# Maxima rows by query halves in attention 1, and three of four weight chunks dequantised on GpSimd

### What does this kernel compute?

```python
# x, ctx: (16, 64, 512); layernorm over the last axis
x = x + tanh(g_xattn[0]) * L0_xattn(layernorm(x), ctx, ...)    # "attention 1"
x = x + tanh(g_ffn[0])   * L0_ffn(layernorm(x), ...)           # kernel + gated LoRA experts
x = x + tanh(g_xattn[1]) * L1_xattn(layernorm(x), ctx, ctx, ...)
x = x + tanh(g_ffn[1])   * L1_ffn(layernorm(x), qweights, scales, bias)

def L0_xattn(x, init, Wq, bq, Wk, bk, Wv, bv):
    q = einsum('dc,bct->btd', Wq, init) + bq
    k = einsum('dc,bct->bdt', Wk, init) + bk[None, :, None]
    attention = softmax(einsum('btd,bds->bts', q, k), axis=-1)
    v = einsum('oc,bct->bto', Wv, x) + bv
    return einsum('bts,bsc->bct', attention, v)

def L1_ffn(x, qweights, scales, bias):          # int8 weights, one scale for 64 of them
    w = (qweights.reshape(-1, 64) * scales).reshape(512, 512)
    return einsum('bsi,oi->bso', x, w) + bias
```

### What was edited?

- A maxima row is turned and copied in two halves of the queries (256 each). The first half of batch 1 is copied by ScalarE ahead of the first exponentials, the second half by VectorE. The transposed scores are issued chunk by chunk.
- The gated value weights (wv0_g) are made by GpSimd and not by ScalarE. The matmul with the mean (u) moves behind the first half of batch 1's transposed scores, VectorE subtracts it straight from the bank, and its copy by ScalarE and one keep_warm matmul go. VectorE's sums of the exponentials stand behind that subtraction.
- The scales are loaded ahead of bias_rows and pack_c. ScalarE casts three chunks instead of two, ahead of a_rows; GpSimd dequantises three instead of two, ahead of its second inverse root; VectorE dequantises one, and three small products move behind it. GpSimd's second low part moves ahead of the third inverse root.

```diff
 # sync
             sp.dma_start(q_words[:], a["q_words"]).then_inc(q_in, 16)
+            sp.dma_start(q_scale[:], a["q_scale"]).then_inc(scale_in, 16)
             sp.dma_start(bias_rows[:], a["bias_rows"]).then_inc(rows_in, 16)
             sp.dma_start(pack_c[:], a["pack_c"]).then_inc(pack_c_in, 16)
-            sp.dma_start(q_scale[:], a["q_scale"]).then_inc(scale_in, 16)
 # ScalarE
+            act.wait_ge(pack_b_in, 16)
+            A(tg[:], gates, ACT.Tanh).then_inc(tg_done, 1)
             query_whole(0)
             query_whole(1)
...
-            A(tg_rstd[:], tg[:, GX0:GX0 + 1], ACT.Copy, scale=rstd[0][:]).then_inc(tr_done, 1)
-            A(wv0_g[:], wv0_t, ACT.Copy, scale=tg_rstd[:]).then_inc(wv0_done, 1)
...
-            def shift_row(b):
+            def shift_row(b, h):
-                act.wait_ge(row_ready, b + 1)
-                A(qa[MAX_ROW:MAX_ROW + 1, b, :], bank[4 * b][0:1, :], ACT.Copy).then_inc(row_done, 1)
+                act.wait_ge(row_ready, 2 * b + h + 1)
+                A(qa[MAX_ROW:MAX_ROW + 1, b, HALF[h]], bank[4 * b + 2 * h][0:1, 0:T // 2], ACT.Copy).then_inc(row_done, 1)
...
-            act.wait_ge(u_ready, 1)
-            A(u_neg[:], bank[1][:, 0:P], ACT.Copy, scale=-1.0).then_inc(u_done, 1)
-            shift_row(0)
+            shift_row(0, 0)
+            shift_row(0, 1)
             act.wait_ge(v0_ready, 1)
             A(v0[:, :, :, 0:C], ...)
+            shift_row(1, 0)
             exponentials(0, 0, [both])
-            shift_row(1)
             exponentials(0, 1, [both])
...
+            for n, k in enumerate(W_ORDER[:3]):
+                A(q_f32[:, n, :], q8[:, k, :], ACT.Copy).then_inc(q_f32_done, 1)
             act.wait_ge(mix_ready, 1)
             A(a_rows[:], ...)
...
-            for k in (1, 2):
-                A(q_f32[:, k - 1, :], q8[:, k, :], ACT.Copy).then_inc(q_f32_done, 1)
...
             gated_bias(0, GF0)
-            gated_bias(1, GF1)
             A(zt[:], ...)
+            weight_high(W_ORDER[0])
...
-            for k in W_ORDER:
+            for k in W_ORDER[1:]:
                 weight_high(k)
+            gated_bias(1, GF1)
 # TensorE
-            keep_warm(1, 1)
+            max_row(0, 0)          # between natural(1, 0) and natural(1, 1)
+            max_row(0, 1)
             # v0 matmuls
+            max_row(1, 0)
             operands(0)
             transposed(0, 0)
-            max_row(1)
+            transposed(0, 1).then_inc(tr_ready, 1)
             pe.wait_ge(v0_done, 1)
+            transposed(0, 2)
+            max_row(1, 1)
+            transposed(0, 3).then_inc(tr_ready, 1)
             operands(1)
             transposed(1, 0)
+            transposed(1, 1).then_inc(tr_ready, 1)
+            pe.wait_ge(exp_done, 1)
+            mm(bank[1][:, 0:P], mean_var[0][:, 0:1].broadcast_to([P, P]), wv0_g[:], ...).then_inc(u_ready, 1)
+            transposed(1, 2)
+            transposed(1, 3).then_inc(tr_ready, 1)
 # VectorE
+            dve.wait_ge(row_ready, 4)
+            v.tensor_copy(qa[MAX_ROW:MAX_ROW + 1, 1, HALF[1]], bank[6][0:1, 0:T // 2]).then_inc(row_last_done, 1)
+            dve.wait_ge(u_ready, 1)
+            v.scalar_tensor_tensor(out=bv0_g[:], in0=bv0_row[:], scalar=tg[:, GX0:GX0 + 1], in1=bank[1][:, 0:P],
+                                   op0=ALU.mult, op1=ALU.subtract).then_inc(bv0_done, 1)
             sum_pair(0, 0, 1)
             sum_pair(0, 1, 2)
+            # gate_select, ahead of these sums before
             sum_all(0)
...
-            # wo1_g, bo_g, bq1_s
             # y0; wait for rstd_done[1]; rstd_g[1]
-            dequantise(0)
             dequantise(3)
+            # wo1_g, bo_g, bq1_s
 # GpSimd
             inverse_root(0)
+            g.tensor_scalar(wv0_g[:], wv0_t, rstd[0][:], tg[:, GX0:GX0 + 1], ALU.mult, ALU.mult).then_inc(wv0_done, 1)
             query_low(0)
...
-            inverse_root(1)
+            dequantise(0)
             dequantise(1)
             dequantise(2)
+            inverse_root(1)
             weight_low(0)
+            weight_low(1)
             inverse_root(2)
             pool.wait_ge(wq1_done, 1)
-            weight_low(1)
             weight_low(2)
             weight_low(3)
```

More of the change, by code:

```diff
@@ L134, in flamingo_pair @@
         shift_g = [sb(f"shift_g{i}", [P, 1]) for i in range(4)]
-        tg_rstd = sb("tg_rstd", [P, 1])
         m_sb = sb("m_sb", [P, V1C])
@@ L147, in flamingo_pair @@
         v0 = sb("v0", [P, KC, PB, C])
-        u_neg = sb("u_neg", [P, P])
         den = sb("den", [P, T // 2])
@@ L184, in flamingo_pair @@
         x3 = sb("x3", [P, T])
-        q_f32 = sb("q_f32", [P, 2, T])
+        q_f32 = sb("q_f32", [P, 3, T])
         w1 = sb("w1", [P, KC, T])
@@ L209, in flamingo_pair @@
         qb_hi0_done, qb_hi1_done = sem("qb_hi0_done"), sem("qb_hi1_done")
-        tr_done, u_ready = sem("tr_done"), sem("u_ready")
-        u_done, den_done, den_t_ready = sem("u_done"), sem("den_done"), sem("den_t_ready")
+        u_ready = sem("u_ready")
+        den_done, den_t_ready = sem("den_done"), sem("den_t_ready")
         cb_hi0_done, cb_hi1_done = sem("cb_hi0_done"), sem("cb_hi1_done")
@@ L219, in flamingo_pair @@
         rg_done = [sem(f"rg_done{i}") for i in range(4)]
-        nat_ready, max_done, row_ready, row_done = sem("nat_ready"), sem("max_done"), sem("row_ready"), sem("row_done")
+        nat_ready, max_done, row_ready = sem("nat_ready"), sem("max_done"), sem("row_ready")
+        row_done, row_last_done = sem("row_done"), sem("row_last_done")
         v0_ready, v0_done, tr_ready, exp_done = sem("v0_ready"), sem("v0_done"), sem("tr_ready"), sem("exp_done")
@@ L240, in flamingo_pair @@
         u1_ready = sem("u1_ready")
-        w1_made = [(w1_dve_done, 1), (w1_pool_done, 1), (w1_pool_done, 2), (w1_dve_done, 2)]
+        w1_made = [(w1_pool_done, 3), (w1_pool_done, 1), (w1_pool_done, 2), (w1_dve_done, 1)]
         w1_hi_done, w1_lo_done = sem("w1_hi_done"), sem("w1_lo_done")
@@ L314, in _ @@
               bias=qk_bias[:]).then_inc(qa_done, 1)
+            act.wait_ge(pack_b_in, 16)
+            A(tg[:], gates, ACT.Tanh).then_inc(tg_done, 1)
             query_whole(0)
             query_whole(1)
[L317 to L320, removed]
-            A(tg_rstd[:], tg[:, GX0:GX0 + 1], ACT.Copy, scale=rstd[0][:]).then_inc(tr_done, 1)
-            act.wait_ge(tr_done, 1)
-            A(wv0_g[:], wv0_t, ACT.Copy, scale=tg_rstd[:]).then_inc(wv0_done, 1)
             act.wait_ge(qa_done, 2)
             A(qb[0:C, 0, :], qa[0:C, 0, :].bitcast(F32), ACT.Copy).then_inc(qb_hi0_done, 1)
-            def shift_row(b):
-                act.wait_ge(row_ready, b + 1)
-                A(qa[MAX_ROW:MAX_ROW + 1, b, :], bank[4 * b][0:1, :], ACT.Copy).then_inc(row_done, 1)
+            def shift_row(b, h):
+                act.wait_ge(row_ready, 2 * b + h + 1)
+                A(qa[MAX_ROW:MAX_ROW + 1, b, HALF[h]], bank[4 * b + 2 * h][0:1, 0:T // 2], ACT.Copy).then_inc(row_done, 1)
             def exponentials(b, g, parts):
@@ L352, in _ @@
             A(den[:], bank[5][:, 0:T // 2], ACT.Copy).then_inc(den_done, 1)
+            act.wait_ge(q_in, 16)
+            for n, k in enumerate(W_ORDER[:3]):
+                A(q_f32[:, n, :], q8[:, k, :], ACT.Copy).then_inc(q_f32_done, 1)
             act.wait_ge(mix_ready, 1)
@@ L356, in _ @@
                 A(b_stack[MIXED, HALF[h]], bank[3][LROWS + R * h:LROWS + R * h + R, 0:T // 2], ACT.Copy).then_inc(b_done, 1)
-            act.wait_ge(q_in, 16)
-            for k in (1, 2):
-                A(q_f32[:, k - 1, :], q8[:, k, :], ACT.Copy).then_inc(q_f32_done, 1)
             def gated_bias(i, g):
@@ L449, in natural, with max_row, transposed @@
                 last.then_inc(nat_ready, 1)
[L451 to L455, removed]
+            def max_row(b, h):
+                pe.wait_ge(max_done, 2 * b + h + 1)
+                for j in range(2):
+                    last = turn(bank[4 * b + 2 * h][0:1, cols(j)], neg_max[:, b, 2 * h + j:2 * h + j + 1], ident)
                 last.then_inc(row_ready, 1)
[L458 to L464, removed]
+            def transposed(b, c):
+                g, j = c // 2, c % 2
+                mm(pair(b, g)[:, j, :], ca[:, b, cols(c)], qa[:, b, :], start=True, stop=False)
+                return mm(pair(b, g)[:, j, :], cb[:, b, cols(c)], qb[:, b, :], start=False, stop=True)
             def operands(b):
-                pe.wait_ge(row_done, b + 1)
+                pe.wait_ge(row_done, b + 2)
+                if b == 1:
+                    pe.wait_ge(row_last_done, 1)
                 pe.wait_ge(cb_hi0_done if b == 0 else cb_hi1_done, 1)
@@ L498, in _ @@
             natural(1, 0)
+            pe.wait_ge(pack_b_in, 16)
+            max_row(0, 0)
             pe.wait_ge(q_full_done, 2)
             natural(1, 1)
-            pe.wait_ge(max_done, 1)
-            keep_warm(1, 1)
+            max_row(0, 1)
             pe.wait_ge(wv0_done, 1)
```

(49 more changed lines are left out.)

### Where does the old version spend its time?

How to read it: one execution, slowest core, us unless ns; L and a number is a source line. 1 busy time by engine, 2 the same in 40 slices (tenths; PEclk the granted TensorE clock), 3 DMA queues, 4 the chain that set the end, 5 groups by cost and what they waited for, 6 DMA issues and landing times.

```text
span 48.6 us, 923 instructions; the slowest of 8 cores (47.9 to 48.7 us)
## 1 busy us (share of the span) xinstructions
PE 43.0 (88%) x338; PEld 27.2 (56%) x338; DVE 32.0 (66%) x73; ACT 26.1 (54%) x57; POOL 24.1 (50%) x31
## 2 busy tenths in 40 slices
PE   3999999799979899999999999998599979999700
PEld 1337445469737433158477767950577468689500
DVE  1503774999958989000956999995779571899820
ACT  0929049996698870080199849575706943330000
POOL 5903603799573000999300499973699500681000
PEclk9999999999999999999999999999999999999999
DMA  0399499899988989998720000000000000000032
GB/s 0 115 272 161 135 393 270 172 244 413 344 172 320 347 246 300 351 368 310 284 115 20 7 0 0 0 7 0 0 0 13 0 7 0 0 0 0 0 115 100
DMA packets 2964, 6.81 MB, mean 140 GB/s; under 512 B 816, under 2 KB 1392, under 8 KB 2704
## 3 DMA queue, kind: packets, MB, share of 16 engines
q1 hardware_dynamic: 2672, 6.36, 44.2%
q10 hardware_dynamic: 288, 0.39, 2.4%
HBM read 6.49 MB, written 0.26 MB: 139 GB/s over the span
## 4 chain that ended last, share of the span: by engine, by line
PE 56%; ACT 12%; POOL 12%; DVE 9%; issue 5%; ACTq 0%; POOLq 0%; DVEq 0%
PE banks L423 10%; PE banks L477 8%; PE banks L678 7%; POOL w L944 6%; ACT prob L335 4%; PE banks L533 4%; POOL w_lo L938 3%; ACT prob L395 3%; PE banks L462 3%; PE banks L448 2%; PE banks L655 2%; PE banks L615 2%; POOL rstd L890 2%; PE banks L463 2%; PE banks L440 2%
## 5 line engine op out<-in xcount | busy, mean ns | idle before, releaser
L423 PE MATMUL banks<-const-bfloat16-1.0 128*128 128x512 bf16 (+1 forms) x18 | 6.5, 485 | 0.8 <-PEq L1024 0.8
L938 POOL TENSOR_TENSOR w_lo<-w,w_hi 128x512 fp32r<-128x512 f32 x4 | 5.5, 1386 | 0.4 <-DVE wq_s L802 0.4
L890 POOL TENSOR_TENSOR rstd<-var_eps,neg_half 128x1 f32<-128x1 f32 x4 | 2.2, 556 | 6.7 <-DVE var_eps L707 6.7
L724 DVE TENSOR_REDUCE neg_max<-banks 128x2 f32<-128x1024 f32 x4 | 4.6, 1218 | 1.0 <-PE banks L448 1.0
L931 POOL TENSOR_TENSOR kern_half<-kern 128x512 f32<-128x512 f32 x2 | 2.6, 1303 | 4.5 <-DVE prob_sum L747 4.5
L423 PEld LDWEIGHTS banks<-const-bfloat16-1.0 128*128 128x128 bf16 x18 | 2.2, 128 | 4.3 <-issue 3.4
L552 PE MATMUL banks<-kern,x1t 128*128 128x256 f32 x16 | 4.5, 392 | 0.0
L335 ACT ACTIVATE prob<-banks 128x1024 f32<-128x1024 f32 (+1 forms) x5 | 4.1, 853 | 0.6 <-PE banks L463 0.6
L743 DVE TENSOR_TENSOR pair_sum<-prob 128x512 f32<-128x512 f32 x4 | 3.6, 895 | 0.9 <-ACT prob L335 0.9
L477 PE MATMUL banks<-prob,v 128*64 128x512 f32 x16 | 3.7, 599 | 0.2 <-ACT prob L335 0.2
L462 PE MATMUL banks<-qa,ca 128*128 128x512 f32 x8 | 3.5, 432 | 0.4 <-ACT qa L330 0.4
(11 more groups left out here) (140 smaller groups left out, 100.6 us busy)
## 6 DMA issues: line engine op xcount, KB each, us to landing
lora_ab<-in_lora_ab SPq DMA_DIRECT2D x4, 512.0 KB, 8.3
kern<-in_kern SPq DMA_DIRECT2D x1, 1024.0 KB, 13.0
q_scale<-in_q_scale SPq DMA_DIRECT2D x1, 1024.0 KB, 17.8
bias_rows<-in_bias_rows SPq DMA_DIRECT2D x1, 512.0 KB, 14.9
pack_c<-in_pack_c SPq DMA_DIRECT2D x1, 321.0 KB, 14.9
ctx<-in_ctx ACTq DMA_DIRECT2D x1, 256.0 KB, 2.8
x_in<-in_x SPq DMA_DIRECT2D x1, 256.0 KB, 3.5
xt_in<-in_xt SPq DMA_DIRECT2D x1, 256.0 KB, 8.1
```

What stands on the lines that cost most here:

```text
L423: mm(bank[b][:, 0:width], idle_stationary, idle_moving[:, 0:width], start=True, stop=True)
L724: v.tensor_reduce(neg_max[:, b, 2 * g:2 * g + 2], pair(b, g)[:], AX.X, ALU.max, negate=True).then_inc(max_done, 1)
L938: g.tensor_tensor(w1_lo[:, k, :], w1[:, k, :], w1_hi[:, k, :].bitcast(F32), ALU.subtract).then_inc(w1_lo_done, 1)
```

### What were the times without the change?

| what | before |
| --- | --- |
| time, median of 3 runs | 50.19 us (50.09 to 51.16) |
| time of the profiled execution | 50.7 us |
| span of its slowest core | 48.7 us |
| PE (TensorE matmuls) busy | 43.0 us, 88% |
| DVE (VectorE) busy | 32.0 us, 66% |
| ACT (ScalarE) busy | 26.1 us, 54% |
| POOL (GpSimd) busy | 24.1 us, 50% |
| DMA queue q1 | 6.36 MB, 44.2% of 16 engines' span |
| granted TensorE clock, mean | 1.000 on the slowest core |

### Did it help?

The edit cost 2.6% of the run time.

The kernel after took 51.73 us (median of 4 runs, 51.63 to 52.26) against 50.47 us before: a ratio of 1.026, 95% interval 1.020 to 1.032. It is slower by more than 2%. Taken again later beside the kernel before, it took 51.59 us against 50.53 us, ratio 1.0223 (1.0201 to 1.0246).

The account below looks back on a forecast made before the run. Attention 1 was taken as bound by ScalarE's exponentials, then TensorE, and the stretch near 31 us by VectorE. Savings and delays summed to x2 likeliest 0.5 us later, shifting the end equally: 50.7 us, range 49.6 to 51.7.

Parts of the forecast that it names:

- within 2%: Whole kernel: time after the change within 2% of before, chance 0.69; faster by over 2% 0.06, slower 0.25.
- The kernel hangs on the start of x2 on VectorE: Near 31 us: VectorE's two dequantisations set x2's start at 31.43 us; any shift of it shifts the end equally.
- The exponentials end 0.7 us sooner: Attention 1, ScalarE: removing the 0.58 us copy of the second maxima row and the wait beside it saves about 0.7 us.
- The late u: Attention 1: VectorE's last sum ends at 20.6 to 21.4 us, not 19.56; GpSimd's kernel sums at 24.6 to 25.4, not 23.59.
- Most of the gain is lost at the denominators: Attention 1: the later sums of the exponentials cost most of ScalarE's 0.7 us gain.
- The second inverse root, behind three dequantisations on GpSimd: Before x2: after dequantisations of 1.3 to 1.5 us each, the 0.56 us root comes at 29.1 to 30.5 us, not 28.04.
- VectorE's own chunk takes 0.7 to 1.7: Before x2: VectorE waits for the root, then dequantises one chunk in 0.7 to 1.7 us, stretched where GpSimd runs beside it.
- Three small products now follow it (0.5 us or more): VectorE, between its own chunk and x2: the three moved products add 0.5 us or more.
- x2 starts between 30.9 and 33.1 us: VectorE: start of x2 after the change, likeliest 0.5 us later than the 31.43 us before.

### Why the direction was right and the size was not

The forecast was 50.7 us, 0.5 us slower, with "within 2%" the likeliest; measured were 51.73 us against 50.47, 2.6% slower, just past the upper end of the range of 49.6 to 51.7. The forecast was counted from 50.19 us, the median of three runs, so 0.28 of the 1.03 us by which it was too low lie in the kernel before and 0.75 in the change.

**The main cause of the measured loss** is that a small product of VectorE waits for GpSimd's second low part. The change moves three small products (the scaled weights wo1_g, a column and a row) behind VectorE's dequantisation, right ahead of x2, the result of the first FFN, and at the same time moves the second low part on GpSimd ahead of the third inverse root, so the two meet: the product wo1_g takes 1.33 us instead of 0.24, and x2, which sets the end, starts 1.2 us late. With the low part alone put back behind the wait for wq1, the product takes 0.24 us on all eight cores, x2 starts 1.1 us sooner, and the kernel takes 50.74 us beside 51.59 for the changed one and 50.53 for the one before (ratios to before 1.0013 and 1.0223). With the three products alone put back to where VectorE waits for the inverse root anyway, x2 starts 1.25 us sooner than in the changed kernel on the two cores that held their clock.

Step by step:

- *The kernel hangs on the start of x2 on VectorE, and what shifts it shifts the end.* Right. From there to the start of the last x4 it takes 14.63 to 14.66 us in both kernels. (The inverse root behind x2, which the forecast calls the second, is the third.)
- *The exponentials end 0.7 us sooner.* Right in kind, too large: 17.70 us against 18.11, 0.4 us. The third block of exponentials starts 0.63 us sooner (15.46 us against 16.09), but the last three now take 2.24 us and not 2.02.
- *The late u (the matmul with the mean, now issued behind half of batch 1's scores) holds the sums, which end at 20.6 to 21.4 us; the kernel sum ends at 24.6 to 25.4.* Right: 21.12 and 25.13 us. With the first two sums moved ahead of the gated bias, which waits for u, the last sum ends 1.1 us sooner.
- *Most of the gain is lost at the denominators.* More than that: their reciprocal starts 0.4 us later than before (23.64 against 23.23). The late sums hold it: with the two sums moved ahead it starts 1.0 us sooner than in the changed kernel, 0.6 us sooner than before the change. The attention part alone (the halved rows, wv0_g on GpSimd, the late u) delays x2 by 0.5 us on cores that hold their clock.
- *The second inverse root, behind three dequantisations on GpSimd, ends at 29.1 to 30.5 us; VectorE's own chunk takes 0.7 to 1.7.* Right: 29.34 us, and 1.62 us beside a low part.
- *"Three small products now follow it (0.5 us or more)."* This is the term that was mis-sized. It stood in the sum at its least value, and they take 1.5 us, from 31.05 us to the start of x2 at 32.56. The forecast saw that VectorE's large operations stretch beside GpSimd and put that into its chunk, but not into the products behind it, whose idle-time length it took. It also didn't weigh that the second low part now starts at the same moment. Those 1.1 us are the difference between a kernel as fast as before (ratio 1.0013) and the measured one.
- *x2 starts between 30.9 and 33.1 us.* It started at 32.56, inside, but not by the terms: those that the forecast names (root, chunk, products) add up to 30.3 to 32.7 us, 0.4 to 0.6 us less than the range that it states, and from the root as it came, 29.34 us, they reach 31.5 us at most. That the start of x2 fell within the range is in part luck.

Without that wait the change is neutral in sum: the root ends 1.34 us later, and from the root to x2 it takes 2.13 us instead of 3.39, since VectorE has one chunk less to dequantise (21.21 to 23.34 against 19.87 to 23.26 us after the first maximum). That it isn't a gain fits the late sums, which hold the root: with the first two moved ahead of the gated bias it ends at least 0.8 us sooner. With the part on the weights alone (three chunks on GpSimd, the products and the second low part moved, the attention as before) the time from the root to x2 was 2.12 us on a core where the product stayed clear and x2 started 0.6 us sooner than before; it was 3.15 and 3.24 us on two cores where the product met the second low part and x2 started 0.7 to 1.1 us later. The rest of that later start is a later root: GpSimd waited for the scales.

The wait itself is alike in all runs: where the first or the third product (128x64 and 128x128 numbers) starts beside a GpSimd operation on 128x512 numbers, it ends 0.04 to 0.09 us behind that one and takes up to 1.35 us; elsewhere 0.21 to 0.24. Where both start within 0.05 us of each other it can go either way. The Trainium skill says in "SBUF — State Buffer", section "Who interferes with whom", that VectorE and GpSimd share one pair of SBUF ports, that a tensor_scalar can be of the kind that takes it, and that whoever comes first keeps it for the whole instruction. The rows agree with it: 1.33 us from 31.05 us on, beside a low part of 1.28 us from the same moment. Two rows set a limit to it. The second product, a column of 128x1, took 0.20 us in the midst of a low part. And beside GpSimd's inverse root, 0.56 us on 128x1 numbers as the profile has it, the third product kept its 0.22 us though it began 0.12 us behind it (27.60 and 27.48 us before the change): there the first to come didn't hold the other for its whole length.

What stays open is why moving the sums ahead of u gave only 1.1% of the time, when x2 started 0.9 to 1.2 us sooner in the profiled execution. In the other executions of that kernel the slowest core's span was 49.0 to 49.5 us, against 49.7 to 50.0 for the changed kernel beside it. On three cores GpSimd waited 0.21 to 0.26 us for the scales, and those cores were the last to start x2 (23.53 to 23.57 us); whether the loads cost more in the timed runs wasn't tried. Nor was it tried why the last three exponentials take longer.

### What carries over to other kernels?

Ahead of the operation that sets the end, don't price a small VectorE operation at its length in idle time: ask what GpSimd runs at that moment, for it can wait for the whole of that one (0.24 us became 1.33 beside a GpSimd operation on 128x512 numbers). A filler pulled forward on GpSimd isn't free because GpSimd was idle there; put it where VectorE has no SBUF-to-SBUF work in its critical stretch. And when an engine's work is put behind a wait for something made late (the sums behind u), count all that hangs on it, on other engines as well, before counting what another engine saves.

### What did the runs show of the hardware that was not expected?

- The order of two engines can undo a gain: with the second root ahead of the third chunk, and so 0.9 us sooner, two products waited (1.26 and 1.22 us) instead of one. It took 4.15 us from the root to x2 instead of 3.2, and x2 started at 24.52 us, as in the unmoved kernel (24.41 to 24.53).
- Whether the product is held up can differ between cores of one execution: with the part on the weights alone it took 0.24 us on one core and 1.26 us on its neighbour. x2 started 1.7 us apart (22.65 and 24.35 us), 1.0 us of it between the root and x2, and 0.7 us in a later root: GpSimd starts its three chunks when the scales are there, at 24.04 and 24.23 us, though one core had begun its work 0.5 us later than the other.
- VectorE's dequantisation of one chunk took 0.68 us where it began just before the low part and 1.62 us where it began 0.2 us behind one. Which comes first hangs on ScalarE: the low part waits for the high part that ScalarE makes. Here is core 2 of the kernel with the first two sums ahead of the gated bias:

```profile
28.18 0.68 DVE L772 TENSOR_TENSOR w<-q_words,q_scale 128x512 f32<-128x512 int8 x1
28.20 1.80 POOL L940 TENSOR_TENSOR w_lo<-w,w_hi 128x512 fp32r<-128x512 f32 x1 [0.18 <-ACT w_hi L363]
28.78 1.26 DVE L787 TENSOR_SCALAR wo_g<-pack_c,tg 128x64 f32<-128x64 f32 x1
```

There the low part was the one to wait, 1.80 us instead of 1.27, and the product behind the chunk waited for it in turn.
